# Eight layers of linear attention: from layer by layer to seventeen steps that pair one row's attention with the other row's MLP

## The reference, cut to the stage that changes

The input x is 2 batch rows of 1024 tokens with 128 features. The program is a chain of seven blocks on it (gated delta rule with MLP, experts with a state space model, linear attention, a quantised MLP, query attention, a second quantised MLP). The change touches only the linear attention, which is added to the residual: x = x + L1_attn_a(layernorm(x)).

## Times and profile before

| | |
|---|---|
| time, median of 3 | 2479.31 us (2477.6 to 2485.79) |
| the profiled execution | 2476.87 us, span 2475.0 us, mean granted clock 0.938 |
| busy over the whole span | PE 2092.6 us (85%), DVE 1740.0 (70%), ACT 1216.3 (49%), POOL 569.4 (23%) |
| first and last start of the copy that opens a layer's group (la_hT) | 1268.7 and 1779.7 us |
| the last affine step and normalisation of the stage | starts at 1840.8 us |

### The profile page before, as it was taken

One profiled execution on the slowest core, in us unless ns is written; L12 is line 12 of the kernel. 1 busy time (PEld: TensorE's weight loads), 2 busy tenths in 40 slices (PEclk: granted clock), 3 DMA queues, 4 the chain that ended last, 5 costly groups with the idle time before them and its releaser, 6 DMA issues. The chain is left out here.

```text
span 2475.0 us, 42442 instructions
## 1 busy us (share of the span) xinstructions
PE 2092.6 (85%) x15601; PEld 1277.7 (52%) x15601; DVE 1740.0 (70%) x4100; ACT 1216.3 (49%) x2044; POOL 569.4 (23%) x438
## 2 busy tenths in 40 slices
PE   4999999998699999999978888888864678888756
PEld 2677777777444454454446666666643411111344
DVE  5677777775556555655577777777778789999667
ACT  2555455552354445444424334333323389999633
POOL 2323333332300100100024443434431200000221
PEclk9899999999899999999989999999986889999978
DMA  1000000000145434435410000000000040100000
GB/s 61 12 12 12 12 7 12 12 12 7 31 122 146 135 94 122 115 96 143 136 49 22 21 21 10 21 16 17 21 0 0 22 170 18 35 18 18 20 0 18
DMA packets 95704, 112.24 MB, mean 45 GB/s; under 512 B 30460, under 2 KB 69172, under 8 KB 95540
## 3 DMA queue, kind: packets, MB, share of 16 engines
q1 hardware_dynamic: 86323, 109.77, 15.7%
q10 hardware_dynamic: 9216, 0.27, 0.2%
HBM read 99.50 MB, written 10.49 MB: 44 GB/s over the span
## 5 line engine op out<-in xcount | busy, mean ns | idle before, releaser
L2637 DVE TENSOR_REDUCE qc_mx<-ps 128x1 f32<-128x1024 f32 x256 | 298.7, 1215 | 17.7 <-PE ps L2653 17.6
L2612 ACT ACTIVATE qc_E<-ps,qc_mx 128x1024 f32<-128x1024 f32 x256 | 284.7, 1114 | 28.1 <-DVE qc_mx L2637 27.9
L1247 DVE TENSOR_TENSOR mx_sg<-mx_sg,mx_us 128x512 f32<-128x512 f32 x192 | 134.3, 700 | 226.0 <-ACT mx_us L1633 225.7
L1629 ACT ACTIVATE mx_sg<-ps 128x512 f32<-128x512 f32 x192 | 114.6, 597 | 209.0 <-PE ps L1401 208.9
L2653 PE MATMUL ps<-qa_qs,qa_ks 64*128 64x512 bf16 x512 | 155.7, 392 | 54.4 <-ACT qc_E L2612 44.9
L1401 PE MATMUL ps<-mx_zT,mx_w 128*128 128x512 f32 x384 | 197.9, 597 | 2.5 <-DMA mx_w<-in_moe_w 2.5
L1404 PE MATMUL ps<-mx_zT,mx_w 128*128 128x512 f32 x384 | 197.0, 595 | 0.0
L1414 PE MATMUL ps<-mx_sg,mx_w 128*128 128x512 f32 x384 | 195.1, 594 | 1.5 <-DMA mx_w<-in_moe_w 1.3
L2662 PE MATMUL ps<-qc_E,qc_vz 128*32 128x512 f32 x1024 | 140.6, 623 | 5.7 <-DVE qc_vz L2631 2.9
L2653 PEld LDWEIGHTS ps<-qa_qs,qa_ks 64*128 64x128 bf16 x512 | 28.0, 94 | 227.0 <-ACT qc_E L2612 211.4
L1633 ACT ACTIVATE mx_us<-ps 128x512 f32<-128x512 f32 x192 | 114.6, 597 | 50.1 <-PE ps L1404 50.0
(11 more groups left out here) (422 smaller groups left out, 4525.6 us busy)
## 6 DMA issues: line engine op xcount, KB each, us to landing
mx_cb<-mx_rows SPq DMA_DIRECT2D x64, 384.0 KB, 3.5
mx_cb<-mx_rows SPq DMA_DIRECT2D x64, 256.0 KB, 4.0
mx_w<-in_moe_w SPq DMA_DIRECT2D x96, 128.0 KB, 2.1
mx_cb<-mx_rows SPq DMA_DIRECT2D x64, 128.0 KB, 3.7
mx_w<-in_moe_w SPq DMA_DIRECT2D x96, 64.0 KB, 3.6
gdn_Ab<-gdn_blocks SPq DMA_DIRECT2D x16, 256.0 KB, 3.2
la_W<-in_la_W SPq DMA_DIRECT2D x16, 256.0 KB, 2.9
qa_qs<-qk_rows SPq DMA_DIRECT2D x8, 512.0 KB, 4.0
```

What stands on the lines that cost most here:

```text
L1247: e.tensor_tensor(sg[:, r, :], sg[:, r, :], us[:, r, :], ALU.mult).then_inc(s["au"], 1)
L2612: e.activation(E[:, t % 3, h, :], slot(u), ACT.Exp, bias=mx[:, u % 8:u % 8 + 1], accum_out=zs[:, u % 8:u % 8 + 1]).then_inc(s["drained"], 1)
L2637: e.tensor_reduce(mx[:, u % 8:u % 8 + 1], slot(u), AX, ALU.max, negate=True).then_inc(s["mx"], 1)
```

```diff
-    Wq, Wkv, Wo = sb("Wq", [P, P]), sb("Wkv", [P, 2 * P]), sb("Wo", [P, P])
-    W1, W2 = sb("W1", [P, 512]), sb("W2", [P, 4, D])
-    colA, colB = sb("colA", [P, 3]), sb("colB", [P, 6])
-    rowA, rowB = sb("rowA", [P, 5, P]), sb("rowB", [P, 3, P])
+    Wq, Wkv, Wo = sb("Wq", [P, 2, P]), sb("Wkv", [P, 2, 2 * P]), sb("Wo", [P, 2, P])
+    W1, W2 = sb("W1", [P, 2, 512]), sb("W2", [P, 2, 4, D])
+    colA, colB = sb("colA", [P, 2, 3]), sb("colB", [P, 2, 6])
+    rowA, rowB = sb("rowA", [P, 2, 5, P]), sb("rowB", [P, 2, 3, P])
...
-    bq1, bk1 = sb("bq1", [P, 1]), sb("bk1", [P, 2, P])
-    sumA, sumB = sb("sumA", [P, P]), sb("sumB", [P, P])
+    bq1 = sb("bq1", [P, 2, 1])
+    sumA, sumB = sb("sumA", [P, 2, P]), sb("sumB", [P, 2, P])
...
-    mlp = mlp_buffers(c, st, "la", W1, colB[:, 2:6], W2, h1T)
...
+    def where(i, j):
+        return i // 2, 2 * (i % 2) + j, 2 * i + j
+    def cols(g):
+        return slice(g * 512, (g + 1) * 512)
+    def pair(k):
+        return ps[:, 1 + k, 0:2 * (P + HL1)].rearrange("p (t n) -> p t n", t=2)
...
-    def add1(e, l, g):
...
+    def weights_a(e, l):
+        e.wait_ge(s[f"wA{l % 2}"], 80 * (l // 2 + 1))
+    def weights_b(e, l):
+        e.wait_ge(s[f"wB{l % 2}"], 64 * (l // 2 + 1))
+    def wait(e, name, v):
+        if v > 0:
+            e.wait_ge(s[name], v)
...
         @block.sync
...
-            with e.Fori(0, NL1 - 1) as l:
...
+            d = c.dram
...
         @block.gpsimd
...
+            def prepare(l):
+                k = l % 2
+                weights_a(e, l)
+                e.tensor_scalar(rowA[:, k, 3, :], rowA[:, k, 3, :], 1.0, None, ALU.add).then_inc(s["bk1"], 1)
+                e.tensor_scalar(bq1[:, k, :], colA[:, k, 2:3], 1.0, None, ALU.add).then_inc(s["bq1"], 1)
+                e.tensor_tensor(sumA[:, k, :], rowA[:, k, 1, :], rowA[:, k, 2, :], ALU.add).then_inc(s["sumA"], 1)
+                weights_b(e, l)
+                e.tensor_tensor(sumB[:, k, :], rowB[:, k, 1, :], rowB[:, k, 2, :], ALU.add).then_inc(s["sumB"], 1)
+            def attention_base(i, j):
+                l, g, n = where(i, j)
+                if l == 0:
+                    e.wait_ge(ln0["out"], GT * g + GT)
+                else:
+                    e.wait_ge(lnb["out"], (l - 1) * NT + GT * g + GT)
+                e.tensor_tensor(grp(base, g), grp(z, g), rows4(rowA[:, l % 2, 0, :]), ALU.mult).then_inc(s["g0"], 1)
+                e.wait_ge(s["g0"], n + 1)
+                e.wait_ge(s["sumA"], l + 1)
+                e.tensor_tensor(grp(base, g), grp(base, g), rows4(sumA[:, l % 2, :]), ALU.add).then_inc(s["base1"], 1)
+            def hidden_base(i, j):
+                l, g, n = where(i, j)
+                e.wait_ge(lna["out"], l * NT + GT * g + GT)
+                e.tensor_tensor(grp(base, g), grp(z, g), rows4(rowB[:, l % 2, 0, :]), ALU.mult).then_inc(s["g1"], 1)
+                e.wait_ge(s["g1"], n + 1)
+                e.wait_ge(s["sumB"], l + 1)
+                e.tensor_tensor(grp(base, g), grp(base, g), rows4(sumB[:, l % 2, :]), ALU.add).then_inc(s["base2"], 1)
...
-            with e.Fori(0, NL1) as l:
...
+            for i in range(LAST + 1):
+                if i < LAST and i % 2 == 0:
+                    prepare(i // 2)
+                if i:
+                    for j in range(2):
+                        ln_rstd(c, e, lna, where(i - 1, j)[1], where(i - 1, j)[0])
+                if i < LAST:
+                    for j in range(2):
+                        attention_base(i, j)
+                if i:
+                    for j in range(2):
+                        hidden_base(i - 1, j)
+                    for j in range(2):
+                        ln_rstd(c, e, lnb, where(i - 1, j)[1], where(i - 1, j)[0])
...
         @block.vector
...
-            with e.Fori(0, NL1) as l:
...
-                    e.tensor_scalar(q1[:, g % 2, :], ps[:, g % 2, :], bq1[:, 0:1], None, ALU.add).then_inc(s["q1"], 1)
...
-                add1(e, l, 0)
...
-                    add1(e, l, g)
...
+            def attention_sum(i, j):
+                l, g, n = where(i, j)
+                e.wait_ge(s["wo"], n + 1)
+                e.wait_ge(s["base1"], n + 1)
+                e.tensor_tensor(grp(base, g), grp(base, g), bank4(c, 3 * j), ALU.add).then_inc(s["y1"], 1)
+                e.wait_ge(s["y1"], n + 1)
+                ln_stats(c, e, lna, g, l)
+            def attention_norm(i, j):
+                l, g, n = where(i, j)
+                ln_apply(c, e, lna, g, l)
+            def kv_bias(i, j):
+                l, g, n = where(i, j)
+                e.wait_ge(s["bk1"], l + 1)
+                bkv = rowA[:, l % 2, 3:5, :].rearrange("p a n -> p (a n)").unsqueeze(1).broadcast_to([P, 2, 2 * P])
+                for k in range(2):
+                    e.wait_ge(s["kvp"], 2 * n + k + 1)
+                    e.tensor_tensor(kv[:, GT * g + 2 * k:GT * g + 2 * k + 2, 0:2 * P],
+                                    ps[:, 1 + k, :].rearrange("p (t n) -> p t n", t=2), bkv, ALU.add).then_inc(s["kv1"], 1)
...
+            def hidden_sum(i, j):
+                l, g, n = where(i, j)
+                e.wait_ge(s["down"], n + 1)
+                e.wait_ge(s["base2"], n + 1)
+                e.tensor_tensor(grp(base, g), grp(base, g), bank4(c, 4 + j), ALU.add).then_inc(s["y2"], 1)
+                e.wait_ge(s["y2"], n + 1)
+                ln_stats(c, e, lnb, g, l)
...
+            def last_affine(g):
+                e.wait_ge(s["wF"], 16)
+                e.wait_ge(lnb["out"], NT * (NL1 - 1) + GT * g + GT)
...
+                if g:
+                    ln_apply(c, e, ln0, g - 1)
+            ln_apply(c, e, ln0, NG - 1)
+            for i in range(LAST + 1):
+                if i:
+                    attention_sum(i - 1, 0)
+                    attention_sum(i - 1, 1)
+                    attention_norm(i - 1, 0)
+                if i < LAST:
+                    kv_bias(i, 0)
+                if i:
+                    attention_norm(i - 1, 1)
+                if i < LAST:
+                    phi_q(i, 0)
+                    kv_bias(i, 1)
+                    phi_k(i, 0)
+                    phi_q(i, 1)
+                    phi_k(i, 1)
+                    states(i)
+                    divide(i, 0)
+                else:
+                    last_affine(0)
+                    last_affine(1)
+                if i:
+                    hidden_sum(i - 1, 0)
+                if i < LAST:
+                    divide(i, 1)
+                if i:
+                    hidden_norm(i - 1, 0)
+                    hidden_sum(i - 1, 1)
+                    hidden_norm(i - 1, 1)
+            ln_apply(c, e, lnf, 0)
+            last_affine(2)
+            ln_apply(c, e, lnf, 1)
+            last_affine(3)
+            last_sum(0)
+            last_sum(1)
+            ln_apply(c, e, lnf, 2)
+            ln_apply(c, e, lnf, 3)
+            last_sum(2)
+            last_sum(3)
         @block.tensor
...
+            def turn(i, j):
+                l, g, n = where(i, j)
+                if l == 0:
+                    e.wait_ge(ln0["out"], GT * g + GT)
+                else:
+                    e.wait_ge(lnb["out"], (l - 1) * NT + GT * g + GT)
+                wait(e, "att", n - 1)
+                transpose_group(c, e, z, 6 + j, g).then_inc(s["tr"], 1)
+            def queries(i, j):
+                l, g, n = where(i, j)
+                weights_a(e, l)
+                e.wait_ge(s["hT"], n + 1)
+                if j:
+                    e.wait_ge(s["qe"], n)
+                else:
+                    wait(e, "y1", n - 1)
+                e.matmul(ps[:, 0, :], Wq[:, l % 2, :], hT[:, cols(g)], start=True, stop=True).then_inc(s["q"], 1)
+            def keys_values(i, j):
+                l, g, n = where(i, j)
+                for k in range(2):
+                    if j:
+                        e.wait_ge(s["kv1"], 2 * (n - 1) + k + 1)
+                    else:
+                        wait(e, "at", 2 * (n - 1) + k + 1)
+                    for t in range(2):
+                        ins = e.matmul(ps[:, 1 + k, t * 256:(t + 1) * 256], hT[:, token(GT * g + 2 * k + t)],
+                                       Wkv[:, l % 2, :], start=True, stop=True)
+                    ins.then_inc(s["kvp"], 1)
+            def state(i):
+                b = i % 2
+                e.wait_ge(s["kf"], 2 * i + 2)
+                wait(e, "y1", 2 * i)
+                for t in range(TPB):
+                    ins = e.matmul(ps[:, 3, 0:P + 1], kv[:, b * TPB + t, 0:P], kv[:, b * TPB + t, P:2 * P + 1],
+                                   start=(t == 0), stop=(t == TPB - 1))
+                ins.then_inc(s["s"], 1)
+            def attend(i, j):
+                l, g, n = where(i, j)
+                e.wait_ge(s["KV"], i + 1)
+                e.wait_ge(s["qf"], n + 1)
+                if j:
+                    e.wait_ge(s["at"], 2 * n)
+                else:
+                    e.wait_ge(s["kv1"], 4 * i + 4)
```

(267 more changed lines are left out.)

188 lines of the change are left out of this document (2 added, 186 removed), and 4 rows, old and new, of the table s.

## The result

The changed kernel takes 2562.67 us (2559.0 to 2568.66, 4 runs) against 2482.39 us before (4 runs of the same comparison): a ratio of 1.0327, with a 95% interval of 1.0298 to 1.0356. It is 80 us slower; 2448 us was forecast.

What follows compares the result with a forecast made beforehand. TensorE was taken to set the linear attention's pace. Fifteen steps of 33.8 us (507) and two ends of about 20 make 547 for 571, 24 less, with the tail 31 less: 2448 us, range 2424 to 2472.

Steps and rivals of the forecast that it cites:

- The size of a full step: Linear attention, each full step: 30.5 us of TensorE work plus 3.3 us idle, so 33.8 us; 15 such steps are 507.
- its way to a slower kernel: VectorE and GpSimd busy together at step boundaries and two-bank exchange with gelu: 38 us a step, kernel 2511 us; slower 0.07.
- The table loads: ScalarE, exp and gelu alternating in every step: four table loads a layer instead of two, 1.28 us each.
- The ends: First and last step, each with one half and little to overlap: about 20 us each.
- The tail: Tail of 29 us, 26.7 of them VectorE's: shrinks by 7 as row 0's part moves into the last step.
- The gain forecast for the pairing: Other row's MLP matmuls fill the attention's waits: 547 us for 571, 24 less, and with the tail 31 less.

## Why the prediction was wrong

**The main cause.** The pairing put GpSimd's elementwise passes over the residual bases beside VectorE's normalisation and phi passes, ahead of the gelu that TensorE waits for. VectorE slows down there by a multiple: four tiles of normalisation took 4.22 us instead of 1.11, a pass of phi 1.77 instead of 0.69. With GpSimd's bases held back by one wait until VectorE's phi was done, and nothing else altered, the changed kernel took 2465.97 us instead of 2562.67, and its full step 34.15 us instead of 40.93. That is the whole loss of 80 us and 12 us more (such differences are taken from the ratios to the kernel before, which was timed anew beside each group of kernels). The same kind of wait in the kernel before gave 13 us, so about 80 of the 93 us belong to the pairing. The page "SBUF — State Buffer" of the Trainium skill, section "Who interferes with whom", says that VectorE and GpSimd share a pair of ports under an exclusive lock, which VectorE needs for tensor_scalar in its two-port mode and for the second input of an instruction with two inputs in SBUF. The rows agree: the slowed instructions are a tensor_scalar from SBUF to SBUF and phi with two inputs in SBUF, while the k and v bias, with one input in PSUM, took 681 ns each beside GpSimd and 685 ns without it. Which mode the normalisation ran in, no run here shows.

**The size of a full step was the term that failed.** The prediction laid 3.3 us of idle time on 30.5 us of TensorE work and got 33.8 us a step. The step measured 40.93 us: TensorE's work was 32.5 us, as its granted clock was 0.89, and its idle time 8.5 us. The idle time is the term that was mis-sized most. Fifteen steps longer by 7.1 us are 107 of the 115 us by which the forecast was short. With the bases held back the step was 34.15 us, but that it comes so near 33.8 is luck: the work was 28.9 us, at a granted clock of 1.00, and the idle time 5.3. The sum had no term for what VectorE's and GpSimd's passes cost each other. The kernel before already showed that they cost something, with a mean of 520 ns for a tile of the attention's normalisation, which is 358 ns in the changed kernel with the bases held back. The prediction named this overlap, together with the two banks before gelu, as its way to a slower kernel, with a step of 38 us, and gave a slower kernel 0.07. The step was longer even than that.

**How the stretch on VectorE became 6.8 us on the step.** About 6.3 us of stretch per step (94.8 us less in the attention's normalisation and the two passes of phi when the bases were held back, over 15 steps) stand on VectorE. Some 4.2 of them, one normalisation and one pass of phi, delay the k and v bias, exp of k, the copy of the hidden input and the first gelu: from the start of that normalisation to the gelu 9.85 us passed, and 5.71 with the bases held back. TensorE has only two banks for the up projections and sat idle 3.94 us for that gelu, a mean of eight steps. Behind this wait its granted clock was 0.56, that is mostly the lower of its two levels (1.2 instead of 2.4 GHz), and two up projections and the state took 6.10 us. With four matmuls of unused result put into the wait the same work took 3.61 us at 1.00 and the kernel 2527.23 us, 32 us less. So 4.1 us of delay and 2.5 us of clock make 6.6 of the 6.8 us. The prediction had no term for what follows the wait. The page "TensorE: Matmul & The Clock Gate" of the Trainium skill, section "HAM oscillation — how this bites in real kernels", describes a loop that pays for a slow clock anew in every turn because of one wait in it; the trace agrees, with a mean granted clock of 0.89 over thirteen steps, and of 1.00 with the wait shortened to 1.28 us.

**The table loads were seen and priced too low in effect.** They are 15 before exp and 15 before gelu, 1283 ns each, as forecast. With exp in the place of gelu, and so one load in the stage, the changed kernel took 2515.91 us, 41 us less; on top of the held-back bases the same exchange gave 21 us (2446.89 against 2465.97). The forecast gave them no term of their own beside the 3.3 us of idle time per step.

**The ends were too short.** 20 us each were forecast for the first and the last step. In the changed kernel, the first q matmul of the second step starts 26.5 us after that of the first (1268.55 to 1295.08). In the last step about 27 us pass between the end of the last projection and the end of the last down projection. The tail, from the last down projection at 1932 to the next stage at 1957.9 us, is about 26 us, against 22 forecast.

**The gain forecast for the pairing was not there.** With the bases held back in the changed kernel it stood at 0.9952 of the kernel before (0.9935 to 0.9969); the kernel before with its attention bases held back stood at 0.9946 (0.993 to 0.9963). TensorE's 16 half layers, from the first q matmul to the last down projection, took 566.7 us in the kernel before (1269.5 to 1836.2 us), 35.4 each. In the changed kernel with the bases held back fifteen full steps took 34.1 each, 19 us less in all, but the first and the last together 52 us, 17 more than one half layer; the tail behind them was 5 us shorter. The full steps had little less idle time than the kernel before: 5.3 us, where its window from 1270 to 1841 us has 5.6 for half a layer:

```profile
1270.00:1841.00 571.00, 482.03 (x2744) 368.55 (x2743) 420.94 (x1263) 212.07 (x302) 239.49 (x207) 0.94 0.06 16
```

So the pairing hardly emptied the waits; most of what a step gained came with the granted clock, 1.00 instead of 0.94. How much the table loads and the step boundary each take of it was not measured apart, and the attention's normalisation of the kernel before was still stretched in this comparison (520 ns a tile).

## What to carry to other kernels

When a reordering makes two engines busy at the same time, price their passes at the duration they have beside each other, and look in the trace before for one instruction form with two durations: here 0.68 and 1.77 us for a pass of phi, or 1.11 and 4.22 for four tiles of normalisation. If VectorE's passes stand on the chain and GpSimd's have slack, one wait that keeps GpSimd out of that stretch can be worth more than the whole reordering. The collision then moves: with the bases held back, the small pass behind the state took 736 ns where it took 229. A wait of TensorE is to be priced with the clock behind it, which the windows of the trace show.

## What was not expected of the hardware

Each short VectorE instruction seems to wait out a whole pass of GpSimd. Four normalisation tiles needed 4.22 us beside passes of 1.27 us, about 1.05 each, while GpSimd's own passes kept 1.27 us there; no run shows this tile by tile. Beside phi, an instruction with two inputs in SBUF, GpSimd's second pass over the hidden base grew too, to a mean of 1585 ns from 1276 when held back. The batch statistics, one input in SBUF, do not stretch: in the kernel before, four of them took 0.87 us both beside a base and away from one. And useless matmuls in a wait made the changed kernel 32 us faster, 1.2% of its time.
